# Reordering the row-maximum slots of a two-pass attention: left and right halves of a query tile side by side

## The chip, the cores and the metric

The kernel runs on one core of a Trainium2 chip. The metric is device time of one execution in microseconds; the median of three executions is compared. A difference under 0.3% is about what a measurement of this kernel cannot tell from no change.

## The reference

A sandwich of layers on 4096 tokens (2 sequences of 2048) of width 256: a feed-forward layer with 4-bit rounding, a state-space scan, the feed-forward layer again, a mixture of experts, causal attention, the experts again. Only attention is touched by the change. Cut to what matters:

```
qkv = x @ W_qkv                                  # 16 heads of 64
q, k = apply_rope(q), apply_rope(k)
dots = einsum('bhid,bhjd->bhij', q, k) * scale
dots = where(causal, -max, dots)                 # n = 2048 keys
attn = softmax(dots, axis=-1)
out = einsum('bhij,bhjd->bhid', attn, v)
```

## The kernel before

`attention_heads` works on pairs of heads: 8 pairs of each of the two sequences, a stream of 16 pairs. The softmax takes two passes. The first pass ("peek") multiplies queries by keys once only to find each query's row maximum. The second pass (`scores`) computes the scores again with the maximum subtracted, takes the exponential on ACT twice (full and high half, L2220 and L2222), the low half on DVE (`low_part`, L2255), and multiplies by the values (`weigh`, L2157 to L2161).

The work of a pair is a *turn* of `STEPS` = 40 steps, v = 0 to 39, 20 for each of its two heads. The program order in each step is, on PE: `scores(v)`, `weigh(v-2)`, one peek slot, perhaps one side job; on DVE: `low_part(v-1)`, `take(v-2)`, `maximum` of the peek slot, the side job's part. Engines take their own instructions strictly in this order, and wait for each other by semaphores.

Peeks run ahead of scores by `LEAD` = 24 steps: step v of turn t does slot s = v + 24 of pair t while v is under 16, and slot s = v - 16 of pair t + 1 from v = 16 on. So head 0 of the next pair has its slots n = 0 to 19 at v = 16 to 35; head 1 has its slots at v = 36 to 39 and, in the next turn, v = 0 to 15. There is one peek area of 1024 columns in PSUM, so a peek's matmuls (L2110, a mask matmul L2113 where the diagonal is in it) wait for the reduce of the peek before (L2282 on DVE).

A slot covers up to 1024 keys (8 blocks of 128) of one tile of 128 queries. Query tiles 0 to 7 need one pass ("whole"). Tiles 8 to 15 need two: `left`, keys 0 to 1023, 8 blocks without a mask, and `right`, the rest up to the diagonal, 1 to 8 blocks. The right parts of tiles 8 and 9, and of 10 and 11, share a slot. Before, the slots of a head are n = 0, 1 (wholes of tiles 0 to 3, two to a slot), n = 2 to 5 (wholes 4 to 7), n = 6 to 13 (lefts 8 to 15), n = 14, 15 (rights 8+9, 10+11), n = 16 to 19 (rights 12 to 15).

Queries and keys of the next pair are made meanwhile, in 8 side jobs ("qk", 0 to 7: queries of chunk 1, keys of chunk 1, queries of chunk 2, and so on; a chunk is 512 tokens, 4 tiles). Their projections are at v = 0, 3, 6, 9, 12, 15, 18, 21 of a turn (table `SIDE`). Each goes: projection on PE, copy by ACT into a ring of two buffers (`raw`, L2198; it waits until the job two before has been rotated), four half-crossing DMAs on SP (L1967), five instructions on POOL (`rotate`, L1880 to L1887), then the stacking DMAs on SP: four for queries (L1904, L1905), six for keys (L1907, L1908, L1909). SP issues `cross(i+1)` ahead of `stack(i)`, and the weights of the pair after next (L1942) after `stack(5)`. This path is used in turns 0 to 14, 15 times in all; for the first pair DVE does the rotations ahead of all peeks. The side jobs at v = 22, 23, 24 and 28 project the values.

The waits of a head-0 peek for its operands come from `chunks_needed`: queries and keys are waited for separately, each when the first slot needs a new chunk. This gives: chunk 1 of both at n = 0 (v = 16), chunk 2 of both at n = 2 (v = 18), queries 3 at n = 6 (v = 22), queries 4 at n = 10 (v = 26), keys 3 at n = 14 (v = 30), keys 4 at n = 16 (v = 32). A count on `stacked[1]` is reached when all six DMAs of a keys chunk have landed.

Of the kernel before, what the change touches and what calls it, by code (L numbers as in the profile page):

```python
# [29 lines left out]
GRP = 512  # L30
NG = TOK // GRP
GT = GRP // P
# [49 lines left out]
def wait_unless_first(eng, sem, value):  # L82

    if isinstance(value, int) and value <= 0:
        return
    eng.wait_ge(sem, value)
# [1386 lines left out]
QT = SEQ // P  # L1473
SPAN = 1024
SB = SPAN // P
# [224 lines left out]
def slots_of_head():  # L1700


    whole = lambda i, base: (i, i, base, 0, i + 1, True)
    left = lambda i: (i, i, 0, 0, SB, False)
    right = lambda i, base: (i, QT + i - SB, base, SB, i + 1 - SB, True)
    slots = [[whole(0, 0), whole(1, GRP)], [whole(2, 0), whole(3, GRP)]] + [[whole(i, 0)] for i in range(4, SB)]
    slots += [[left(i)] for i in range(SB, QT)]
    slots += [[right(i, 0), right(i + 1, GRP)] for i in range(SB, SB + GT, 2)]
    return slots + [[right(i, 0)] for i in range(SB + GT, QT)]


def chunks_needed():

    queries, keys = [0], [0]
    for slot in slots_of_head():
        queries.append(max(queries[-1], max(i // GT + 1 for i, *_ in slot)))
        keys.append(max(keys[-1], max((first + nb - 1) // GT + 1 for _, _, _, first, nb, _ in slot)))
    return queries, keys


def pieces_of_head():


    pieces = []
    for Q in range(CH):
        pieces += [(Q, [(k, 0, 0), (k + 1, GRP, 0)]) for k in range(0, Q * GT, 2)]
        pieces += [(Q, [(Q * GT, 0, 0), (Q * GT + 1, GRP, 1)]), (Q, [(Q * GT + 2, 0, 2), (Q * GT + 3, 2 * P, 3)])]
    return pieces


SLOTS, PIECES_S = slots_of_head(), pieces_of_head()
Q_CHUNKS, K_CHUNKS = chunks_needed()
NH = len(PIECES_S)
assert len(SLOTS) == NH
STEPS = 2 * NH
# [67 lines left out]
def attention_heads(nc, ident, dram, rope, xh, xl, unit, per_unit, soft, acc, x_parked, acc_parked, name):  # L1803
# [4 lines left out]
    with ExitStack() as ctx:  # L1808
# [32 lines left out]
        crossed_over, stacked, shifted = ([sem(f"{n}{r}") for r in range(2)]  # L1841
                                          for n in ("crossed_over", "stacked", "shifted"))
# [16 lines left out]
        slot = lambda p, s: p * STEPS + s  # L1859
# [3 lines left out]
        q_count = lambda p, n: (p * CH + n) * Q_STACKS * 16  # L1863
        k_count = lambda p, n: (p * CH + n) * K_STACKS * 16
# [152 lines left out]
        def _(pe):  # L2017
# [3 lines left out]
            def turn(t, b, kind, done):  # L2021
                for v in range(STEPS):
                    if has_piece(kind, v):
                        scores(t, b, v, kind)
                    if v >= 2 and has_piece(kind, v - 2) or v < 2 and has_piece(kind, -1):
                        weigh(t, b, v - 2)
                    peek_at = slot_at(kind, v)
                    if peek_at:
                        peek(t, b, kind, *peek_at)
                    job = side_job(kind, v)  # L2030
                    if job:
                        side(t, b, *job)
# [60 lines left out]
            def peek(t, b, kind, rel, s):  # L2093

                p, h, n = t + rel, s // NH, s % NH
                at = (b if rel == 0 else 1 - b) * SEQ
                if h == 0 and Q_CHUNKS[n + 1] > Q_CHUNKS[n]:
                    pe.wait_ge(stacked[0], q_count(p, Q_CHUNKS[n + 1]))
                if h == 0 and K_CHUNKS[n + 1] > K_CHUNKS[n]:
                    pe.wait_ge(stacked[1], k_count(p, K_CHUNKS[n + 1]))  # L2100
                wait_unless_first(pe, maxed, slot(p, s - len(peek_banks) + 1 if kind == BEFORE else s))
                bank = peek_bank(kind, s)
                for i, _, base, first, nb, diagonal in SLOTS[n]:
                    mine = q_both[h][:, at + i * P:at + (i + 1) * P]
                    for c in range(0, nb, GT):
                        width = min(GT, nb - c) * P
                        masked = diagonal and c + GT >= nb
                        keys = slice(at + (first + c) * P, at + (first + c) * P + width)
                        out = bank[:, base + c * P:base + c * P + width]
                        last = pe.matmul(out, mine, k_twice[h][:, keys], start=True, stop=not masked)  # L2110
                    if diagonal:
                        end = base + nb * P
                        last = pe.matmul(bank[:, end - P:end], ident16[:, :], mask16[:, :], start=False, stop=True)  # L2113
                last.then_inc(peeked, 1)
# [369 lines left out]
```

## Time and profile before

| | |
|---|---|
| three runs | 4961.9, 4975.44, 4977.32 us; median 4975.44 us |
| the profiled execution | 4961.9 us, span 4960.3 us |
| busy in the span | PE 74%, DVE 75%, ACT 52%, POOL 48% |
| attention's peeks | 2677 to 4403 us of the span |
| one turn of attention (turn 3) | 108.6 us |

The span is the stretch that the profile records; 1.6 us of the run's time lie outside it. PE is the matmul engine, PEld its weight loads, SPq the DMA-issuing queue of SP. In rows with a bracket, it gives the engine's idle time ahead of the row and what ended it. A landing is the moment at which a DMA's data and semaphore are there.

### The profile page before, as it was taken

What the parts mean: (1) busy time and instruction counts of PE and PEld (TensorE: products, weight loads), DVE (VectorE), ACT (ScalarE), POOL (GpSimd) and SP (SyncE); (2) the same over time, 40 slices, a digit from 0 to 9 for tenths busy, and PEclk for the clock granted to TensorE, in tenths of its full rate; (3) what the DMA queues carried; (4) which work ended last, traced back from release to release, by engine and by line L of the source; (5) the groups of instructions that cost most, each with busy time, mean ns of one, the idle gap of its engine ahead of it and who ended that gap; (6) DMA issues with size and microseconds to landing.
All of it is one profiled execution on the core that took longest, in us unless ns stands there. A gap on an engine that the chain in (4) does not pass through costs nothing. (4 is left out here: it accounts for less than half of the span.)

```text
span 4960.3 us, 84705 instructions
## 1 busy us (share of the span) xinstructions
PE 3653.6 (74%) x28907; PEld 2574.3 (52%) x28907; DVE 3715.6 (75%) x4463; ACT 2571.2 (52%) x4134; POOL 2373.9 (48%) x1532
## 2 busy tenths in 40 slices
PE   2997545555555559966945998999989999985495
PEld 1664224444343436655832665666656666664484
DVE  6993589999999989960056998999989899975101
ACT  1222456666666642221312777777767777774131
POOL 0220268888888852202022676665656676600202
PEclk9999877777777779967967999999999999996697
DMA  2000000011000100023632222222222222202254
GB/s 87 0 0 4 7 22 30 30 30 30 30 30 29 31 33 0 0 71 126 190 113 74 54 58 53 59 55 66 55 63 54 54 57 56 54 14 89 81 186 151
DMA packets 236314, 276.23 MB, mean 56 GB/s; under 512 B 63820, under 2 KB 183557, under 8 KB 234561
## 3 DMA queue, kind: packets, MB, share of 16 engines
q1 hardware_dynamic: 223056, 244.85, 18.1%
q0 software_dynamic: 8704, 24.35, 1.4%
q8 instruction: 192, 3.15, 0.3%
q10 hardware_dynamic: 4224, 2.76, 0.3%
q14 instruction: 138, 1.12, 0.1%
HBM read 152.60 MB, written 36.04 MB: 38 GB/s over the span
## 5 line engine op out<-in xcount | busy, mean ns | idle before, releaser
L2255 DVE TENSOR_TENSOR att_b_prob_low<-att_b_prob,att_b_prob_high 128x1024 f16<-128x1024 f32 (+2 forms) x640 | 794.8, 1242 | 63.9 <-ACT att_b_prob_high L2222 61.1
L2220 ACT ACTIVATE att_b_prob<-att_b_score,att_soft 128x1024 f32<-128x1024 f32 (+2 forms) x640 | 633.4, 990 | 218.4 <-PE att_b_score L2133 141.6
L2282 DVE TENSOR_REDUCE att_b_neg_max<-att_b_peek 128x1 f32<-128x1024 f32 (+2 forms) x749 | 666.9, 903 | 47.1 <-PE att_b_peek L2113 31.2
L1030 PE MATMUL mix_scan_hT<-ident,mix_scan_h 128*128 128x128 f32 x1024 | 248.4, 389 | 535.0 <-DVE mix_scan_h L978 500.2
L2222 ACT ACTIVATE att_b_prob_high<-att_b_score,att_soft 128x1024 f16<-128x1024 f32 (+2 forms) x640 | 630.4, 985 | 11.7 <-PE att_b_o L2161 6.6
L1030 PEld LDWEIGHTS mix_scan_hT<-ident,mix_scan_h 128*128 128x128 f32 x1024 | 171.0, 196 | 649.9 <-DVE mix_scan_h L978 442.7
L2157 PE MATMUL att_b_o<-att_b_vh,att_b_prob_high 128*128 128x65 f16 x4352 | 461.8, 195 | 40.1 <-DVE att_b_prob_low L2255 29.3
L2157 PEld LDWEIGHTS att_b_o<-att_b_vh,att_b_prob_high 128*128 128x128 f16 x4352 | 400.8, 98 | 129.7 <-DVE att_b_prob_low L2255 75.9
L2131 PE MATMUL att_b_score<-att_b_q_both,att_b_k_twice 128*128 128x512 f16 (+3 forms) x1280 | 445.6, 348 | 28.7 <-ACT att_b_prob_high L2222 18.5
L2161 PE MATMUL att_b_o<-att_b_vh,att_b_prob_low 128*128 128x65 f16 x4352 | 460.9, 194 | 0.0
L2159 PE MATMUL att_b_o<-att_b_vl,att_b_prob_high 128*128 128x64 f16 x4352 | 460.3, 193 | 0.0
L2133 PE MATMUL att_b_score<-att_b_q_shift,att_b_k_low 65*128 65x512 f16 (+3 forms) x1280 | 441.3, 349 | 0.0
L1422 DVE TENSOR_TENSOR moe_exp_y<-moe_exp_y_ps,moe_b 128x256 f32<-128x256 f32 x64 | 24.2, 420 | 553.3 <-PE moe_exp_y_ps L1370 553.3
L963 DVE RECIPROCAL mix_scan_inv<-mix_scan_inv 128x512 f32<-128x512 f32 x128 | 426.2, 3329 | 13.1 <-POOL mix_scan_inv L840 13.1
L2159 PEld LDWEIGHTS att_b_o<-att_b_vl,att_b_prob_high 128*128 128x128 f16 x4352 | 398.7, 98 | 33.6 <-issue 0.3
L1041 PE MATMUL mix_scan_yT<-mix_scan_hcT,ident 128*128 128x256 f32 x1024 | 414.0, 549 | 0.1
L197 POOL TENSOR_TENSOR ffn_q<-ffn_y,ffn_scale 128x704 f32<-128x704 f32 (+1 forms) x128 | 127.9, 1016 | 597.2 <-DVE ffn_y L191 597.2
L1880 POOL TENSOR_TENSOR att_b_raw<-att_b_raw,att_b_cos 128x512 f32<-128x512 f32 x120 | 182.1, 1517 | 465.4 <-DMA att_b_crossed<-att_b_raw 465.2
L2161 PEld LDWEIGHTS att_b_o<-att_b_vh,att_b_prob_low 128*128 128x128 f16 x4352 | 398.1, 97 | 0.0
L2110 PE MATMUL att_b_peek<-att_b_k_twice,att_b_q_both 128*128 128x512 f16 (+1 forms) x1248 | 345.6, 353 | 42.0 <-DVE att_b_neg_max L2282 33.1
L859 POOL TENSOR_TENSOR mix_scan_dub<-mix_scan_factor,mix_scan_inv 128x1024 f32<-128x1024 f32 x128 | 301.3, 2354 | 38.6 <-POOL mix_scan_inv L855 38.4
L978 DVE TENSOR_TENSOR_SCAN mix_scan_h<-mix_scan_a,mix_scan_state,mix_scan_dub 128x512 f32<-128x512 f32 x256 | 313.1, 1262 | 1.4 <-POOL mix_scan_dub L859 1.4
(344 smaller groups left out, 9513.4 us busy)
## 6 DMA issues: line engine op xcount, KB each, us to landing
moe_w<-in_L_ffn_W_dram SPq DMA_DIRECT2D x64, 1024.0 KB, 8.2
mix_scan_b_row<-mix_b_rows SPq DMA_DIRECT2D x128, 256.0 KB, 3.1
att_b_crossed<-att_b_raw SPq DMA_DIRECT2D x512, 64.0 KB, 2.0
att_b_q_both<-att_b_halves SPq DMA_DIRECT2D x240, 64.0 KB, 2.0
att_b_k_twice<-att_b_halves SPq DMA_DIRECT2D x240, 64.0 KB, 2.0
moe_slots_in<-moe_route_zero SPq DMA_DIRECT2D x2, 4096.0 KB, 14.6
moe_exp_x<-moe_slots_in SPq DMA_DIRECT2D x32, 256.0 KB, 4.5
moe_slots_out<-moe_exp_y POOLq DMA_DIRECT2D x32, 256.0 KB, 6.4
```

What stands on the lines that cost most here:

```text
L963: dve.reciprocal(one, one).then_inc(inverse_ready, 1)
L1030: last = pe.transpose(hT_ps[:, j * D + m * P:j * D + (m + 1) * P], hs[:, b * W + m * GRP + t * P:b * W + m * GRP + (t + 1) * P], ident[:, :])
L1041: last = pe.matmul(yT_ps[half][:, j * D:(j + 1) * D], ident[:, :], hcT[:, b * W + t * D:b * W + (t + 1) * D], start=(n == 0 and j == 0), s ...
L2131: pe.matmul(out, k_twice[h][:, keys], q_both[h][:, b * SEQ + queries.start:b * SEQ + queries.stop], start=True, stop=False)
L2133: last = pe.matmul(out, k_low[h][0:HEAD + 1, keys], q_shift[h][0:HEAD + 1, queries], start=False, stop=not diagonal)
L2157: pe.matmul(out, prob_high[:, at], v_cols[:, s, 0:HEAD + 1], start=first, stop=False, skip_group_check=True)
L2159: pe.matmul(out_v, prob_high[:, at], vl[:, s * HEAD:(s + 1) * HEAD], start=False, stop=False, skip_group_check=True)
L2161: last = pe.matmul(out, prob_low[:, at], v_cols[:, s, 0:HEAD + 1], start=False, stop=final, skip_group_check=True)
L2220: act.activation(prob[:, at:at + width], score[m % 2][:, 0:width], ACT.Exp, scale=soft[:, 0:1])
L2222: act.activation(prob_high[:, at:at + width], score[m % 2][:, 0:width], ACT.Exp, scale=soft[:, 0:1])\
L2255: dve.tensor_tensor(prob_low[:, at:at + width], prob[:, at:at + width], prob_high[:, at:at + width], ALU.subtract).then_inc(low_ready, 1)
L2282: last = dve.tensor_reduce(neg_max[:, first + col:first + col + 1], peek_bank(kind, s)[:, base:base + nb * P], AX.X, ALU.max, negate=True)
```

## The change

The slots of a head come in another order, and the waits for operands are computed in another way. The new order from n = 6 is: left 8, left 9, rights 8+9, left 10, left 11, rights 10+11, left 12, right 12, left 13, right 13, left 14, right 14, left 15, right 15. The number of slots (20) and the work in each are as before. `chunks_needed` goes; a head-0 peek now waits for queries and keys of the same chunk together, when the highest query tile of its slot is in a new chunk: chunk 1 at n = 0, chunk 2 at n = 2, chunk 3 at n = 6 (v = 22), chunk 4 at n = 12 (v = 28).

```diff
--- before.py
+++ after.py
@@ -1704,18 +1704,11 @@
     left = lambda i: (i, i, 0, 0, SB, False)
     right = lambda i, base: (i, QT + i - SB, base, SB, i + 1 - SB, True)
     slots = [[whole(0, 0), whole(1, GRP)], [whole(2, 0), whole(3, GRP)]] + [[whole(i, 0)] for i in range(4, SB)]
-    slots += [[left(i)] for i in range(SB, QT)]
-    slots += [[right(i, 0), right(i + 1, GRP)] for i in range(SB, SB + GT, 2)]
-    return slots + [[right(i, 0)] for i in range(SB + GT, QT)]
-
-
-def chunks_needed():
-
-    queries, keys = [0], [0]
-    for slot in slots_of_head():
-        queries.append(max(queries[-1], max(i // GT + 1 for i, *_ in slot)))
-        keys.append(max(keys[-1], max((first + nb - 1) // GT + 1 for _, _, _, first, nb, _ in slot)))
-    return queries, keys
+    for i in range(SB, SB + GT, 2):
+        slots += [[left(i)], [left(i + 1)], [right(i, 0), right(i + 1, GRP)]]
+    for i in range(SB + GT, QT):
+        slots += [[left(i)], [right(i, 0)]]
+    return slots
 
 
 def pieces_of_head():
@@ -1729,7 +1722,6 @@
 
 
 SLOTS, PIECES_S = slots_of_head(), pieces_of_head()
-Q_CHUNKS, K_CHUNKS = chunks_needed()
 NH = len(PIECES_S)
 assert len(SLOTS) == NH
 STEPS = 2 * NH
@@ -2094,10 +2086,10 @@
 
                 p, h, n = t + rel, s // NH, s % NH
                 at = (b if rel == 0 else 1 - b) * SEQ
-                if h == 0 and Q_CHUNKS[n + 1] > Q_CHUNKS[n]:
-                    pe.wait_ge(stacked[0], q_count(p, Q_CHUNKS[n + 1]))
-                if h == 0 and K_CHUNKS[n + 1] > K_CHUNKS[n]:
-                    pe.wait_ge(stacked[1], k_count(p, K_CHUNKS[n + 1]))
+                top = max(i for i, *_ in SLOTS[n])
+                if h == 0 and (n == 0 or top // GT > max(i for i, *_ in SLOTS[n - 1]) // GT):
+                    pe.wait_ge(stacked[0], q_count(p, top // GT + 1))
+                    pe.wait_ge(stacked[1], k_count(p, top // GT + 1))
                 wait_unless_first(pe, maxed, slot(p, s - len(peek_banks) + 1 if kind == BEFORE else s))
                 bank = peek_bank(kind, s)
                 for i, _, base, first, nb, diagonal in SLOTS[n]:
```

## Rows read from the trace of the kernel before

**Rows 1.** Page, part 1: busy time, share of the span and instructions of each engine.

```profile
PE 3653.6 (74%) x28907; PEld 2574.3 (52%) x28907; DVE 3715.6 (75%) x4463; ACT 2571.2 (52%) x4134; POOL 2373.9 (48%) x1532
```

**Rows 2.** Busy time by stretch: turn 3 by v = 16-21, 22-27, 28-35; then turn 2.

```profile
core 0: us, PE busy (x) PEld busy (x) DVE busy (x) ACT busy (x) POOL busy (x), PEclk, DMA share, GB/s
3082.30:3099.00 16.70, 15.12 (x216) 10.10 (x215) 14.91 (x20) 10.83 (x14) 15.92 (x10) 1.00 0.33 72
3099.00:3119.60 20.60, 19.72 (x264) 14.07 (x261) 18.31 (x22) 16.27 (x19) 15.60 (x11) 1.00 0.28 66
3119.60:3138.40 18.80, 18.17 (x247) 12.71 (x245) 18.73 (x24) 15.32 (x18) 7.02 (x5) 1.00 0.20 44
...
2967.40:3082.30 114.90, 103.57 (x1315) 69.25 (x1314) 99.35 (x120) 82.06 (x97) 71.59 (x46) 0.99 0.24 53
```

**Rows 3.** Timeline of SP's queue in turn 3: start, duration, then the DMA issued.

```profile
3102.76 0.60 SPq L1909 DMA_DIRECT2D att_b_k_low<-att_b_halves  x1
...
3105.24 2.46 SPq L1967 DMA_DIRECT2D att_b_crossed<-att_b_raw  x4
...
3122.36 0.60 SPq L1909 DMA_DIRECT2D att_b_k_low<-att_b_halves  x1
```

**Rows 4.** The same two last stacking DMAs in turn 0 and in turn 14.

```profile
2768.67 0.60 SPq L1909 DMA_DIRECT2D att_b_k_low<-att_b_halves  x1
...
2787.82 0.60 SPq L1909 DMA_DIRECT2D att_b_k_low<-att_b_halves  x1
...
4323.02 0.60 SPq L1909 DMA_DIRECT2D att_b_k_low<-att_b_halves  x1
...
4341.64 0.60 SPq L1909 DMA_DIRECT2D att_b_k_low<-att_b_halves  x1
```

**Rows 5.** Line L1909 as a whole: time from issue to landing.

```profile
DMA to landing us min/median/max: 2.0/2.0/3.7
```

**Rows 6.** Timeline of DVE: reduces of slots 6 and 12, turns 0, 3, 14; a 640-wide one.

```profile
2765.89 1.22 DVE L2282 TENSOR_REDUCE att_b_neg_max<-att_b_peek 128x1 f32<-128x1024 f32 x1
...
2786.20 1.22 DVE L2282 TENSOR_REDUCE att_b_neg_max<-att_b_peek 128x1 f32<-128x1024 f32 x1
...
3099.63 1.22 DVE L2282 TENSOR_REDUCE att_b_neg_max<-att_b_peek 128x1 f32<-128x1024 f32 x1
...
3119.65 1.21 DVE L2282 TENSOR_REDUCE att_b_neg_max<-att_b_peek 128x1 f32<-128x1024 f32 x1
...
3130.50 0.81 DVE L2282 TENSOR_REDUCE att_b_neg_max<-att_b_peek 128x1 f32<-128x640 f32 x1
...
4320.23 1.22 DVE L2282 TENSOR_REDUCE att_b_neg_max<-att_b_peek 128x1 f32<-128x1024 f32 x1
...
4339.90 1.22 DVE L2282 TENSOR_REDUCE att_b_neg_max<-att_b_peek 128x1 f32<-128x1024 f32 x1
```

**Rows 7.** Timeline of all engines at v = 22 of turn 3.

```profile
3098.99 0.59 PE L2110 MATMUL att_b_peek<-att_b_k_twice,att_b_q_both 128*128 128x512 f16 x2
...
3099.38 0.59 ACT L2198 COPY att_b_raw<-att_b_side 128x512 f32<-128x512 f32 x1 [3.25 <-POOL att_b_halves L1887]
...
3100.02 0.23 PE L2068 MATMUL att_b_side<-att_b_wh,att_xh 128*128 128x128 f16 x1 [0.44 <-ACT att_b_raw L2198]
...
3102.50 0.69 DVE L2299 TENSOR_TENSOR att_b_vl<-att_b_side,att_b_vh 128x512 f16<-128x512 f32 x1 [1.65 <-ACT att_b_vh L2204]
```

**Rows 8.** Timeline of POOL in turn 3: first of job 0, last of job 5, first of job 7.

```profile
3047.18 1.27 POOL L1880 TENSOR_TENSOR att_b_raw<-att_b_raw,att_b_cos 128x512 f32<-128x512 f32 x1 [34.22 <-DMA att_b_crossed<-att_b_raw]
...
3098.14 1.16 POOL L1887 TENSOR_TENSOR att_b_halves<-att_b_raw,att_b_halves 128x512 f16<-128x512 f32 x1
...
3110.35 1.68 POOL L1880 TENSOR_TENSOR att_b_raw<-att_b_raw,att_b_cos 128x512 f32<-128x512 f32 x1 [3.27 <-DMA att_b_crossed<-att_b_raw]
```

**Rows 9.** Busy time by stretch around a gap in PE's work, late in turn 2.

```profile
3032.00:3035.70 3.70, 0.05 (x1) 0.00 (x0) 1.10 (x2) 0.29 (x1) 0.00 (x0) 1.00 0.40 80
3037.00:3040.00 3.00, 3.00 (x22) 1.60 (x20) 1.16 (x2) 1.83 (x2) 0.00 (x0) 0.50 0.01 3
3040.50:3045.00 4.50, 4.45 (x56) 2.75 (x55) 3.97 (x6) 3.64 (x5) 0.00 (x0) 1.00 0.27 61
```

**Rows 10.** Waits from 3655 to 3700 us (turn 8): longest wait of DVE.

```profile
DVE att_acc L2314 <- DMA att_acc_parked<-att_acc: 15.2, 1, 15.2
```

## The prediction

> **What bounds the kernel now.** I read the page's busy shares first: no engine is above 75% of the whole span [rows 1], so the question is what bounds attention, the only stage touched. Then busy time by stretch, cut at the steps of one turn. Turn 3 takes 108.6 us (3082.3 to 3190.9). In its steps v = 22 to 35 DVE works 18.31 of 20.60 us and then 18.73 of 18.80 us, PE 19.72 and 18.17 us [rows 2]. So there is no room in the last third of a turn: what arrives late there ends late. Then the timelines of POOL and SP, for the other resource. POOL rotates jobs 0 to 5 from 3047.18 to 3099.30 (its last row's start and length), 52.1 us or 8.7 us a job, without a pause that matters, while PE projects a job only every three steps. ACT's copy of job 7 has to wait 3.25 us for the end of job 5 (the ring has two buffers), and PE's next side job behind it waits 0.44 us [rows 7, 8]. So from v = 0 to v = 22 a turn goes at POOL's pace, and from there on at DVE's with PE close behind. The kernel before meets the point where they change over with the keys of chunk 3 still in the making, and doesn't need them until v = 30.
>
> **The change part by part.** *The slots' work.* Number, widths, matmuls, masks and reduces per head are the same; only their place differs. Cost of the reorder itself: up to v = 21, nothing, since POOL's pace covers it (if that cover were gone, the steps would be DVE's, with the same sum). From n = 12 on, head 0 has 52 blocks before and 58 after (8+5+8+6+8+7+8+8). A reduce of 8 blocks takes 1.22 us, of 5 blocks 0.81 us [rows 6], so a block is 0.14 us and 6 blocks are 0.8 us moved from ahead of v = 28 to behind it. By itself that is zero in sum; it matters only because of the waits below.
>
> *The wait at v = 22 (n = 6).* Before it needs queries 3 alone; now keys 3 too, job 5, which POOL ends at 3099.30 and whose last stacking DMA is issued at 3102.76 [rows 3]. The landing is 2.0 us after issue [rows 5], so 3104.8. PE starts that peek at 3098.99 now [rows 7]. PE would stand still for 5.8 us. Behind it on PE stand values job 0, `scores(23)`, `weigh(21)`; ACT runs out of scores after step 22, DVE waits with `maximum`. The reduce that starts at 3099.63 would start at 3104.8 + 0.6 (the peek's matmuls) = 3105.4, 5.7 us later. The first and the last of the 15 turns say the same: landing 2770.7 and 4325.0, so reduces at 2771.3 and 4325.6 against 2765.89 and 4320.23, 5.4 us each [rows 4, 6]. It is not accidental: both moments are set by the end of job 5. Over the 15 turns I found 5.4 to 6.6 us, mean 5.6.
> Not all of it is lost. Before, the side job behind that peek waited for ACT anyway and its DVE part began 2.87 us after the reduce, with 1.65 us idle ahead of it [rows 6, 7]; after a stall ACT has nothing left to do and the same chain takes about 2.0 us. That gives back 0.9: 4.7 us.
>
> *The clock.* The nearest row to a TensorE stall of this length is the gap late in turn 2: PE did nothing for 3.7 us, and the granted clock was then 0.50 (1.2 GHz, the lower level) from 3037 to 3040 with PE busy all of the time, and 1.00 again after [rows 9]. The low stretch lasts between 3.0 and 4.8 us (3035.7 to 3040.5 at most) and costs half its length in PE's work, 1.5 to 2.4 us; I take 1.7. I add it: PE is nearly saturated in v = 22 to 27 (19.72 of 20.60), so it has nothing to pay with. 6.4 us. If DVE alone set the pace, this term would be zero; if pipeline refill comes on top, the gap of turn 2 gives the upper end: that turn took 114.9 us against 108.6, 6.3 us for a gap of 3.7, that is 2.6 us beyond the gap [rows 2, 9].
> The Trainium skill says in "TensorE: Matmul & The Clock Gate" (HAM oscillation — how this bites in real kernels) that waiting for data between bursts puts the array back to half rate, so that each burst begins cold. By that rule the stall costs more than its length, 6.4 us a turn; without it 4.7. The trace of the gap agrees.
>
> *The wait at v = 28 (n = 12).* Before, queries 4 were needed at v = 26 and keys 4 only at v = 32; now both at v = 28. Job 7 starts at 3110.35, held by its crossing DMAs, which SP issues at 3105.24 behind the stacking of job 5 and three weight loads [rows 3, 8]. None of these wait for PE, so the first stall doesn't move them. The last stacking DMA of keys 4 is issued at 3122.36, landing 3124.4, reduce of slot 12 at the earliest 3125.0; before it started at 3119.65, so 5.3 us. Turns 0 and 14: 2789.8 and 4343.6, against 2786.20 and 4339.90, 4.2 and 4.3 us [rows 3, 4, 6]. Mean over 14 turns 4.3 (3.3 to 5.8). DVE already comes there 6.4 - 0.8 = 5.6 us late, so this second wait mostly finds its keys there. Without the clock term it comes 3.9 us late and the second wait sets 4.3. In either case it is a floor: a turn loses at least 4.3 + 0.8 = 5.1 us from there, less what DVE's slack absorbs, so I take 4.6 as lowest.
>
> *Sum of a turn.* 6.4 us at v = 22, minus 0.8 at v = 28 and plus 0.8 behind it: 6.4. The next turn's job 0 is projected at its v = 0, so POOL starts later by as much and finds the same situation: the loss comes again in each turn. That is so in 14 of 15 turns. In turn 8 DVE waits 15.2 us at v = 26 for the parked sums [rows 10]; that DMA stands in SP's queue behind POOL's last stacks, not behind PE, so it ends when it did, and the stall goes into that wait. There only work moved behind v = 26 counts, 5 blocks, 0.7 us. The first pair's peeks (turn before 0) find all operands ready: nothing.
>
> *Waits that go.* The wait for queries 4 moves from v = 26 to 28: it was small, and DVE comes late anyway. Nothing is gained.
>
> Total: 14 x 6.4 + 0.7 = 90 us on the profiled execution's 4961.9 = 5052. That execution is the fastest of three and 13.5 us below their median; from the median it is 5066. I predict 5060.
>
> **The rivals.** *The floor (rival A).* The clock doesn't fall or PE's loss is hidden, and slack eats part: 4.6 us a turn, 14 x 4.6 + 1 = 65, so 5027 to 5040. For it: DVE is only 0.9 busy in v = 22 to 27. Against: the row of the gap.
> *The dear stall (rival B).* PE's gap costs as in turn 2, 2.6 us beyond its length, 5.8 + 2.6 = 8.4 us: 118 us, 5080 to 5095. For it: that row. Against: there PE stopped before `scores`, so ACT and DVE had a chain to refill; here it stops at the peek, with `scores` done.
> *Faster (rival C).* Light slots are now spread between heavy ones. If the idle time of DVE in the POOL-paced part (14.91 of 16.70 us busy in v = 16 to 21 [rows 2]; 1.8 us) came from uneven slots, and if keys 3 were in time, each turn would gain about 1.8 us, 14 x 1.8 = 25, 4937 to 4950. It decides from the point at which job 5 ends 5.8 us earlier, about 7.7 us a job in place of 8.7. The Trainium skill ("GPSIMD Engine Reference", Specifications) has GpSimd share its SBUF interfaces with VectorE instructions of two SBUF inputs; by it POOL would speed up where `low_part` is thinned out, but `low_part` stays in its step. The trace shows no cause by which jobs 0 to 5, all ahead of the first stall, would be quicker.
> *The wait is hidden anyway (rival D).* Within 0.3%. It needs the peek at v = 22 to be reached after the landing; in the first, the fourth and the last turn it is reached 5.4 to 5.8 us before.
>
> **How the numbers follow.** Forecast 0.70, A 0.14, B 0.11, C 0.02, D 0.03. Only C is faster; D alone is no change; the rest is slower. The range reaches from A to B: 5025 to 5095; it leaves out C and D and the ends of A and B, about 0.1.
>
> **What would show it.** Right: in 14 of 15 turns PE idle 5 to 6 us ahead of a peek (L2110) at v = 22, put down to a stacking DMA; a clock of 0.5 just after it; turns of about 115 us; POOL's wait for crossings longer by about 6 us a turn, its jobs unchanged; turn 8 nearly as long as it was; a second wait at v = 28 that is short. Wrong if the peek at n = 6 doesn't wait, if most of the idle time sits at v = 28, or if turns grow by much less than PE's stall, which would mean that DVE was ahead in slack that the stretches don't show.

## The result and the profile after

The changed kernel takes 5061.77 us (median of four runs, 5059.96 to 5062.34), the kernel before 4976.38 us (four runs, 4961.9 to 4981.36): 85.4 us more, ratio 1.0174, 95% interval 1.0158 to 1.019. Slower, clear of the measurement.

The profiled execution took 5068.41 us with a span of 5066.7. The page's numbers of instructions are those of [rows 1]: no engine has more to do. PE's busy time is 44 us longer, 25 us of it in attention, where its clock was lower (rows below).

```profile
PE 3697.3 (73%) x28907; PEld 2605.5 (51%) x28907; DVE 3704.5 (73%) x4463; ACT 2570.4 (51%) x4134; POOL 2389.1 (47%) x1532
```

The span is 106.4 us longer, but 17 us of that lie ahead of attention, where nothing was changed: this execution was 7 us above the median of its kernel, the one shown of before 14 us below its own. Another 3.7 us lie behind attention. Cut at the first and the last peek, busy time by stretch gives attention's part. First the kernel before, then the changed one:

```profile
2677.00:4403.30 1726.30, 1588.75 (x20188) 1061.99 (x20186) 1569.08 (x1872) 1265.93 (x1473) 1085.86 (x675) 0.98 0.24 54
```

```profile
2694.00:4506.00 1812.00, 1613.54 (x20182) 1082.95 (x20180) 1559.99 (x1872) 1265.33 (x1474) 1101.63 (x675) 0.96 0.23 52
```

1812.0 against 1726.3 us: 85.7 us, the whole difference of the medians. The clock granted to PE fell from 0.98 to 0.96 of full speed.

The same view of turn 3, cut at the same steps as [rows 2] (v = 16 to 21, 22 to 27, 28 to 35), and then the whole of the turn:

```profile
3117.30:3134.00 16.70, 15.12 (x215) 10.10 (x213) 14.95 (x19) 10.76 (x14) 15.92 (x10) 1.00 0.33 72
3134.00:3160.10 26.10, 20.52 (x262) 15.52 (x260) 17.39 (x24) 16.20 (x19) 14.73 (x11) 0.87 0.36 83
3160.10:3179.00 18.90, 18.29 (x249) 12.69 (x247) 18.39 (x23) 15.39 (x19) 8.31 (x5) 1.00 0.01 2
3117.30:3231.50 114.20, 103.36 (x1311) 69.97 (x1310) 99.42 (x121) 82.16 (x96) 73.72 (x46) 0.96 0.24 52
```

The first stretch is 16.7 us as before, the third 18.9 against 18.8. All of it is in the second: 26.1 us against 20.6, with the clock at 0.87 and not 1.00.

What stands at the head of the second stretch is in the timeline of PE in the changed kernel; L2102 is the peek's matmul (L2110 before). Turns 0, 3 and 14:

```profile
2786.79 1.01 PE L2102 MATMUL att_b_peek<-att_b_k_twice,att_b_q_both 128*128 128x512 f16 x2 [5.45 <-issue]
...
3139.47 0.60 PE L2102 MATMUL att_b_peek<-att_b_k_twice,att_b_q_both 128*128 128x512 f16 x1 [5.38 <-DMA att_b_k_low<-att_b_halves]
...
4421.57 1.01 PE L2102 MATMUL att_b_peek<-att_b_k_twice,att_b_q_both 128*128 128x512 f16 x2 [5.35 <-issue]
```

The timelines of SP's queue and of DVE show why. The last stacking DMAs of keys 3 and keys 4 in turn 3, and the reduces of slots 6 and 12 (L1901 and L2274 answer to L1909 and L2282):

```profile
3137.35 0.60 SPq L1901 DMA_DIRECT2D att_b_k_low<-att_b_halves  x1
...
3156.26 0.60 SPq L1901 DMA_DIRECT2D att_b_k_low<-att_b_halves  x1
```

```profile
3140.53 1.23 DVE L2274 TENSOR_REDUCE att_b_neg_max<-att_b_peek 128x1 f32<-128x1024 f32 x1 [5.89 <-PE att_b_peek L2102]
...
3160.10 1.22 DVE L2274 TENSOR_REDUCE att_b_neg_max<-att_b_peek 128x1 f32<-128x1024 f32 x1
```

Keys 3 are issued at 3137.35 and landed 2 us later, at 3139.35; the peek starts at 3139.47. Where the page says "issue" in the other two turns it is the same wait: the landing was there 0.1 to 0.2 us earlier, so the profile names no releaser. Counted from the cut of the turn (3117.3 us, 3082.3 before: the end of the reduce of v = 15), the keys land as before: keys 3 at 22.1 us (22.5 before), keys 4 at 41.0 (42.1). The reduce of slot 6 moved from 17.3 to 23.2 us, that of slot 12 from 37.3 to 42.8. Keys 4 are there 1.8 us ahead of that reduce; in none of the 15 turns does PE stand idle for them at v = 28.

The clock after the stall, busy time by stretch in turn 3 (the first stretch is the stall itself):

```profile
3134.00:3139.40 5.40, 0.09 (x3) 0.00 (x0) 0.64 (x1) 2.61 (x3) 5.17 (x5) 0.71 0.35 77
3139.50:3142.50 3.00, 3.00 (x23) 2.45 (x24) 1.23 (x1) 0.00 (x0) 1.61 (x2) 0.50 0.69 183
3142.50:3145.50 3.00, 3.00 (x39) 2.21 (x37) 1.79 (x3) 2.06 (x3) 0.65 (x1) 0.91 0.42 92
3145.50:3150.00 4.50, 4.48 (x83) 3.86 (x81) 4.00 (x8) 3.58 (x6) 4.42 (x3) 1.00 0.11 23
```

PE restarts at 1.2 GHz, as after the gap in [rows 9], and so it does in all 15 turns: the clock stays at 0.50 for 2.8 to 5.9 us from the start of the peek, 4.3 on average. Turn 8 took 126.7 us against 126.8, since the wait of [rows 10] shrank by what the stall took:

```profile
DVE att_acc L2306 <- DMA att_acc_parked<-att_acc: 8.6, 1, 8.6
```

The other 13 turns that can be measured from v = 15 to v = 15 took 116.0 us on average against 109.8: 6.2 us each. (The last stall, in turn 14, is the fourteenth to be paid; there the reduce of v = 15 to the next one took 108.6 against 102.6.)

### The profile page after: what moved, and what is told of

It reads as the page before. It is cut to its first block and busy times, and to the rows that moved or that the text cites. A ratio compares the mean times of both kernels' runs of the same rounds, so it can differ in the third digit from the quotient of the medians.

```text
span 5066.7 us, 84689 instructions
## 1 busy us (share of the span) xinstructions
PE 3697.3 (73%) x28907; PEld 2605.5 (51%) x28907; DVE 3704.5 (73%) x4463; ACT 2570.4 (51%) x4134; POOL 2389.1 (47%) x1532
## 5 line engine op out<-in xcount | busy, mean ns | idle before, releaser
L2247 DVE TENSOR_TENSOR att_b_prob_low<-att_b_prob,att_b_prob_high 128x1024 f16<-128x1024 f32 (+2 forms) x640 | 780.4, 1220 | 64.0 <-ACT att_b_prob_high L2214 55.2
L2274 DVE TENSOR_REDUCE att_b_neg_max<-att_b_peek 128x1 f32<-128x1024 f32 (+1 forms) x748 | 667.8, 906 | 143.1 <-PE att_b_peek L2102 115.8
L2102 PE MATMUL att_b_peek<-att_b_k_twice,att_b_q_both 128*128 128x512 f16 (+1 forms) x1248 | 351.9, 359 | 119.0 <-DMA att_b_k_low<-att_b_halves 47.0
L1872 POOL TENSOR_TENSOR att_b_raw<-att_b_raw,att_b_cos 128x512 f32<-128x512 f32 x120 | 194.4, 1620 | 443.7 <-DMA att_b_crossed<-att_b_raw 443.7
```

The source lines that it names most:

```text
L2247: dve.tensor_tensor(prob_low[:, at:at + width], prob[:, at:at + width], prob_high[:, at:at + width], ALU.subtract).then_inc(low_ready, 1)
L2274: last = dve.tensor_reduce(neg_max[:, first + col:first + col + 1], peek_bank(kind, s)[:, base:base + nb * P], AX.X, ALU.max, negate=True)
```

## The experiments

"Before" in each is the kernel before, run on the same chip beside it.

**The first wait alone.** Old order, one wait earlier:

```diff
 Q_CHUNKS, K_CHUNKS = chunks_needed()
+K_CHUNKS = [max(k, 3) if n > SB - 2 else k for n, k in enumerate(K_CHUNKS)]
```

> The old order of slots, and the old waits but for one: keys 3 are already waited for at n = 6 (v = 22), keys 4 only at n = 16 (v = 32). My theory (the stall at v = 22 sets the loss, 4.7 us of it waiting and 1.7 us the lower clock behind it): 14 x 6.4 = 90 us over before, as much as the whole change, 1.7 to 1.9 per cent. Rival 1 (the clock costs nothing because PE has slack; the second wait at v = 28 sets the loss): 14 x 4.7 = 66 us, 1.3 per cent. Rival 2 (the mixing of left and right slots costs something of its own): clearly less than the whole change.

5063.69 us against 4978.21, ratio 1.0164 (1.015 to 1.0178): 85.5 us, the loss of the whole change, though no slot is moved and keys 4 are not waited for until v = 32. PE's longest waits in this kernel, in total, times, and the longest:

```profile
PE att_b_peek L2111 <- DMA att_b_k_low<-att_b_halves: 45.9, 11, 6.2
PE att_b_peek L2111 <- issue: 37.9, 7, 5.5
```

In the kernel before the first of these is 2.2 us in all. So the wait at v = 22 is enough to explain the time; the second wait and the order aren't needed for it.

**The new way of waiting in the old order.**

```diff
-                if h == 0 and (n == 0 or top // GT > max(i for i, *_ in SLOTS[n - 1]) // GT):
+                if h == 0 and (n == 0 or top // GT > max(i for slot in SLOTS[:n] for i, *_ in slot) // GT):
```

(on the changed kernel, with `slots_of_head` as before.)

> The old order of slots with the new way of waiting: queries and keys together, chunk 3 at n = 6 (v = 22), chunk 4 at n = 10 (v = 26). My theory (a peek waits for the landing of keys 4, 41.3 us after v = 15 on average, and its reduce began at 30.8 us there, so 11.1 us late): 11 to 13 us a turn, the upper end with a second low-clock stretch, in 14 turns 155 to 180 us over before, 3.1 to 3.6 per cent, so more than the whole change. Rival (what costs is the new order, the waits are hidden): under 20 us.

5137.34 us, ratio 1.032 (1.0305 to 1.0336): 159 us, 11.4 a turn. Peeks wait for keys 102.5 us in 26 pieces and 38.0 in 7 more:

```profile
PE att_b_peek L2100 <- DMA att_b_k_low<-att_b_halves: 102.5, 26, 5.6
PE att_b_peek L2100 <- issue: 38.0, 7, 5.6
```

Both joined waits in the old order cost nearly twice the change. The new order, which moves the second one from v = 26 to v = 28, makes it milder.

**The new order with exact waits.** Here `slots_of_head` is the changed one, and `chunks_needed` and its waits stay.

> The new order of slots with the old, exact waits: keys 3 at n = 8 (v = 24), queries 4 at n = 12 (v = 28), keys 4 at n = 13 (v = 29). My theory (order by itself is free, keys 3 are there by v = 24, and only keys 4 are late at v = 29: landing 41.9 us with the matmuls, the reduce otherwise due at 39.5): 2.4 + 0.8 = 3.2 us a turn, 14 turns 45 us, 0.9 per cent over before, half of the change. PE idle about 3 us at that peek; if the clock falls there too, up to 70 us. Rival (the stall comes with the order whatever the waits): as the whole change, 86 us.

5011.35 us, ratio 1.0067 (1.0051 to 1.0082): 33 us, 2.4 a turn, somewhat under the 45 forecast. Keys 3 are there by v = 24; the reduce of slot 6 is at 17.3 us again. The peek at v = 29 waits for keys 4. Its rows in turns 3 and 7, and the clock in the stall and behind it, first in turn 3 and then in turn 7:

```profile
3145.14 0.44 PE L2112 MATMUL att_b_peek<-att_b_k_twice,att_b_q_both 128*128 128x512 f16 x2 [2.83 <-DMA att_b_k_low<-att_b_halves]
...
3590.22 0.52 PE L2112 MATMUL att_b_peek<-att_b_k_twice,att_b_q_both 128*128 128x512 f16 x2 [2.83 <-DMA att_b_k_low<-att_b_halves]
```

```profile
3142.30:3145.10 2.80, 0.01 (x1) 1.00 0.53 114
3145.20:3148.20 3.00, 3.00 (x41) 1.00 0.46 108
3148.20:3151.20 3.00, 3.00 (x41) 1.00 0.02 5
...
3587.40:3590.20 2.80, 0.00 (x0) 1.00 0.53 114
3590.40:3593.40 3.00, 3.00 (x17) 0.51 0.43 101
3594.00:3597.00 3.00, 3.00 (x52) 1.00 0.00 0
```

Two stalls of the same 2.83 us ended differently: in turn 3 the clock stayed up, in turn 7 it fell to 1.2 GHz. Over before, turn 3 is 2.6 us longer and turn 7 3.8. Of the seven stalls of 2.4 to 3.2 us in this run six were followed by 3.0 to 3.4 us at 1.2 GHz; the three of 1.4 to 1.7 us were not. So the 33 us hold a share for the clock too, which no run separates.

The rest of the 85 us, some 52, comes only with joining the waits, which asks for keys 3 two slots and for keys 4 one slot before a slot reads them: left 8 and left 9 read keys 0 to 1023, chunks 1 and 2, left 12 no more.

**Filling the stall in the changed kernel.**

```diff
+                fill = h == 0 and n == SB - 2 and kind != BEFORE
+                if fill:
+                    wait_unless_first(pe, maxed, slot(p, s))
+                    now = b * SEQ
+                    for c in range(24):
+                        cols = slice(now + c % GT * GRP, now + (c % GT + 1) * GRP)
+                        pe.matmul(peek_ps[:, c % 2 * GRP:(c % 2 + 1) * GRP], q_both[h][:, now:now + P],
+                                  k_twice[h][:, cols], start=True, stop=True)
```

> The changed kernel, with 24 matmuls of 512 columns added on PE ahead of the wait at n = 6 (v = 22), into the peek area, whose result the peek overwrites. They take about 5.2 us, in which PE would stand still. My theory (the lower clock after the stall costs 1.7 us a turn): the clock stays at 1.00 after v = 22 and the time falls by up to 14 x 1.3 = 18 us against the changed kernel (the second wait at v = 28 is a floor 0.5 to 1.2 us lower), about 1.3 to 1.4 per cent over before. Rival (the clock stretch is covered by slack): as the changed kernel, 1.7 per cent over before, or a little slower, as the fill overruns the stall.

5038.97 us, ratio 1.0119 (1.0104 to 1.0135): 60.8 us over before and 23 under the changed kernel, by giving PE more to do; up to 18 had been expected. The timeline has the filling in the place of the stall, and the clock stays up:

```profile
3125.59 5.34 PE L2096 MATMUL att_b_peek<-att_b_k_twice,att_b_q_both 128*128 128x512 f16 x24
...
3131.06 0.60 PE L2110 MATMUL att_b_peek<-att_b_k_twice,att_b_q_both 128*128 128x512 f16 x2
```

```profile
3125.50:3131.00 5.50, 5.43 (x33) 1.00 0.34 75
3131.00:3134.00 3.00, 2.94 (x40) 1.00 0.63 177
3134.00:3137.00 3.00, 3.00 (x50) 1.00 0.49 109
```

The reduce of slot 12 comes at 41.2 to 41.9 us in all turns but 8 and 14, and in 7 of the 15 PE now stands idle for keys 4 at v = 28, for 0.25 to 1.0 us: the second wait begins to show.

**The same filling with the first wait alone**, where no second wait can be a floor.

> The old order with keys 3 waited for at v = 22 and keys 4 at v = 32 (the run of the first wait alone), with the 24 filling matmuls ahead of that wait. There is no second wait here that could be a floor. My theory (waiting 4.7 us, the clock 1.7): 14 x 4.7 = 66 us over before, 20 to 25 us under the run without the filling. Rival (the filled changed kernel was held up only by its second wait, and the wait at v = 22 costs less): under 50 us over before.

5033.0 us against 4977.68, ratio 1.0113 (1.0097 to 1.0128): 55.3 us, or 3.9 a turn, and 30.7 us under the run without filling, 2.2 a turn. Busy time from 2800 to 4400 us, first in the run without the filling and then in this one, shows the clock at 0.96 and 0.99:

```profile
2800.00:4400.00 1600.00, 1434.65 (x18037) 970.44 (x18036) 1395.56 (x1650) 1132.12 (x1318) 981.36 (x613) 0.96 0.23 53
```

```profile
2800.00:4400.00 1600.00, 1490.93 (x18654) 992.58 (x18653) 1406.12 (x1673) 1147.88 (x1340) 995.12 (x630) 0.99 0.24 54
```

The filling ends 0.1 to 1.2 us ahead of the landing of keys 3 in every turn, so it delays no peek. The waiting is dearer than the rival's 50 us and cheaper than my 66; the clock is dearer than my 1.7.

**A shorter rotation, before and after the change.** A probe of POOL's pace; the product with the sines is left out on 448 of 512 columns, so the kernel leaves most of the rotation incomplete.

```diff
-            c.link(eng.tensor_tensor(crossed[:, ring], crossed[:, ring], sin[:, at], ALU.mult))
+            part, of = slice(r * GRP, r * GRP + 64), slice(i // 2 * GRP, i // 2 * GRP + 64)
+            c.link(eng.tensor_tensor(crossed[:, part], crossed[:, part], sin[:, of], ALU.mult))
```

> The kernel before, with one of POOL's five instructions of a rotation (the product with the sines, L1882, 1.7 us on average) done on 64 of its 512 columns, so the rotation of queries and keys is left incomplete. Each job is about 1.4 us shorter. My theory (a turn goes at POOL's pace from v = 0 to 22): ACT's wait for job 5 ahead of its copy of job 7 goes, DVE's 7 us of idle time in a turn shrink by 3 to 6, so 45 to 90 us faster than before, 4890 to 4935. Rival (POOL's pace is a symptom, PE and DVE set the time themselves): within 15 us of before.

4899.51 us, ratio 0.9843 (0.9827 to 0.9858): 78 us faster, though POOL is idle for a third of each turn. Not all of it need be POOL's pace: on the page DVE's busy time is 23 us less (3692.3 against 3715.6) for the same instructions, 15 of them on its 640 low parts (1218 ns on average against 1242). Some 55 us remain, 3.7 a turn, that are waiting that went. So POOL's pace does set the time of a turn's first half. ACT's waits for POOL went from 150.5 us to

```profile
ACT att_b_raw L2199 <- POOL att_b_halves L1888: 30.6, 24, 2.0
```

> The changed kernel with the same shortened rotation (the product with the sines on 64 of 512 columns). Keys 3 land about 8 us earlier counted from v = 0. My theory (the whole loss of the change is the wait for keys, the order is free): 0 to 20 us above the short rotation in the order before, no PE idle time of over 2 us at v = 22. Rival (the new order has a cost of its own): as far above it as the change is above before, 86 us, with no stall in sight.

4957.91 us, ratio 0.9961 (0.9948 to 0.9974), 58 us above the short rotation in the old order. My number was wrong, and so was the sight of no stall. The row of PE in turn 3 (over the 15 turns the stall is 1.9 to 5.2 us):

```profile
3106.41 1.03 PE L2103 MATMUL att_b_peek<-att_b_k_twice,att_b_q_both 128*128 128x512 f16 x2 [3.73 <-DMA att_b_k_low<-att_b_halves]
```

I had moved the keys and left the peek where it was. But PE gets to v = 22 by POOL's pace too, so a quicker POOL brings the peek forward as well (PE's side jobs wait for ACT's copies, and these for POOL). The run shows that the two are tied; it doesn't tell order from waits.

**The new order in head 1 only.** No wait for operands hangs on head 1, so this does. `maximum` and `peek` take the slots from a list by head:

```diff
+BY_HEAD = [SLOTS, slots_of_head(1)]
...
-                for i, _, base, first, nb, diagonal in SLOTS[n]:
+                for i, _, base, first, nb, diagonal in BY_HEAD[h][n]:
```

> The kernel before with the new order of slots in head 1 of each pair only; head 0, whose peeks alone wait for operands, keeps the old order and the old waits. My theory (mixing left and right slots is free by itself, neither dearer nor better balanced): within 0.3 per cent of before. Rival (the order has a price of its own, which the runs so far could have hidden under the waits): 1 to 3 us a turn in each head, 15 to 45 us slower.

4980.56 us against 4977.68 (11 and 21 runs), ratio 1.0006 (0.9997 to 1.0015). No difference: in head 1 mixing lefts and rights is free, and evens nothing out either.

**Towards a faster kernel: three side jobs moved**, on the kernel before.

```diff
-        ... 16: ("mrow", 1, 0), 18: ("qk", 6, 1), 21: ("qk", 7, 1),
-        22: ("v", 0, 1), ...
+        ... 16: ("mrow", 1, 0), 19: ("qk", 6, 1), 21: ("v", 0, 1),
+        22: ("qk", 7, 1), ...
```

> The kernel before with three side jobs moved: job 6 from v = 18 to 19, job 7 from v = 21 to 22, values job 0 from v = 22 to 21. ACT's copy of job 7, which waits 3.25 us for POOL, comes a step later. By my theory the turn then meets the next late thing, queries 4 (job 6) at v = 26, which POOL ends as before, so little is won: 0 to 25 us faster. Rival (the copy's wait is what the turn loses): 15 x 2.5 = 38 us or more faster.

4976.37 us, ratio 0.9995 (0.9985 to 1.0005): nothing. ACT's waits for POOL halved, from 150.5 to 73.9 us, and peeks now wait for queries 4 at v = 26:

```profile
PE att_b_peek L2110 <- DMA att_b_q_both<-att_b_halves: 26.0, 15, 2.4
```

**Queries 4 ahead of keys 3**, with these moves. The kind and chunk of a job come from a list, and the last chunk of each kind gets a semaphore of its own (`stacked_last`); core of the edit:

```diff
+JOBS = [(0, 0), (1, 0), (0, 1), (1, 1), (0, 2), (0, 3), (1, 2), (1, 3)]
...
-                        tokens = slice(c * SEQ + i // 2 * GRP, c * SEQ + (i // 2 + 1) * GRP)
-                        cols = slice((i % 2 * KD + c) * PAIR, (i % 2 * KD + c + 1) * PAIR)
+                        which, chunk = JOBS[i]
+                        tokens = slice(c * SEQ + chunk * GRP, c * SEQ + (chunk + 1) * GRP)
+                        cols = slice((which * KD + c) * PAIR, (which * KD + c + 1) * PAIR)
```

> The kernel before with the same moves, and with the jobs in another order: queries 4 ahead of keys 3 (jobs 5 and 6 swap what they make), with waits of their own for the last chunks. Old order of slots. Then queries 4 land 8 us earlier against v = 26, keys 3 8 us later against v = 30. By my theory the tightest of all is then queries 3 at v = 22, with 2.8 us to spare: up to 15 x 2.5 = 38 us faster than before, 4940 to 4965. Rival (nothing before v = 26 was waiting for queries 4): as with the later copies alone.

4948.01 us against 4977.78, ratio 0.9945 (0.9932 to 0.9959): 30 us faster than before, 114 us faster than the change. It beats both. One turn from v = 15 to v = 15, busy time by stretch, first in the kernel before and then here:

```profile
3299.30:3407.50 108.20, 102.59 (x1319) 69.19 (x1318) 101.14 (x120) 82.41 (x97) 72.65 (x46) 1.00 0.25 55
```

```profile
3306.10:3412.70 106.60, 101.60 (x1319) 69.35 (x1318) 99.83 (x120) 82.79 (x97) 72.27 (x46) 1.00 0.25 56
```

Mean of 13 turns 108.0 us against 109.8.

**The job order alone**, with the side jobs at their old steps.

> The run with queries 4 ahead of keys 3, but with the side jobs at their old steps (job 6 at v = 18, job 7 at v = 21, values job 0 at v = 22). With the moves it was 30 us faster than before; the moves alone gave nothing. My theory (two late things stand one behind the other, ACT's copy of job 7 at v = 21 and queries 4 at v = 26, and only both together give time): 0 to 10 us faster than before. Rival (the job order alone does it): 25 to 30 us faster.

4977.84 us against 4977.68, ratio 0.9999 (0.999 to 1.0008). Neither edit gives anything alone, both give 30 us. ACT's waits for POOL, in the run with the moves alone and then in this one:

```profile
ACT att_b_raw L2198 <- POOL att_b_halves L1887: 73.9, 48, 3.1
```

```profile
ACT att_b_raw L2220 <- POOL att_b_halves L1900: 142.0, 68, 3.4
```

In the run with both edits they are 73.9 us too, and peeks wait for operands 0.5 us in sum (1.4 with the job order alone; 26.0 for queries 4 and 3.2 for keys with the moves alone). So each edit alone leaves the wait that the other one takes away.

## Why the prediction was right, and where its terms were off

The time was forecast at 5060 and came at 5062, and the mechanism is the one named; several terms of the sum and one of the signs missed. Step by step:

*What bounds a turn* (POOL's pace to v = 22): right. The short rotation shows it with 78 us, at least some 55 of them by the pace, the largest gain of all runs, from an engine that is 48% busy.

*The wait at v = 22*: right in place and nearly in length. The forecast was a stall of 5.4 to 5.8 us ahead of the peek; turns 0, 3 and 14 have 5.45, 5.38 and 5.35, and all 15 turns 5.35 to 5.62. (With the landings as the trace of before has them, and not 2.0 us after each issue, the forecast's means of 5.6 and 4.3 us would have been 5.8 and 4.5.) The first wait alone gives the whole loss.

*What of it stays*: off. I gave back 0.9 of 5.6 us and kept 4.7; measured is 3.9 a turn (the filled first wait, 55.3 / 14). In that run the reduce of slot 12 is mostly some 4.3 us late, so 1.3 or so of the stall is won back between v = 22 and 28; the rest, some 0.4, goes later in the turn and I can't place it.

*The clock*: right in kind, too small. 1.7 us forecast, 2.2 measured (30.7 / 14). The row of PE's gap [rows 9] gave 1.5 to 2.4, and I took the lower part of it. The changed kernel's own clock says 2.1: half of the 4.3 us at 1.2 GHz behind a stall. The two misses have opposite signs: 3.9 + 2.2 = 6.1 for 4.7 + 1.7 = 6.4. The total is 85.4 / 14 = 6.1 a turn. That the forecast came within 2 us is partly luck: from the median before, my 90 us give 5066, and 5060 came of a base chosen between 4962 and 4975. The Trainium skill says in "TensorE: Matmul & The Clock Gate" (HAM oscillation — how this bites in real kernels) that a wait for data between bursts of matmuls puts the array back to half rate, so that the next burst starts cold. The trace agrees, with 0.50 behind the stall in all 15 turns; the filling shows what it costs: more matmuls, less time.

*The second wait, at v = 28*: right: in the changed kernel PE never stands idle there, and without it (first wait alone) the time is the same. It lies close below: with the stall filled, PE is held there in 7 turns, and the changed kernel comes 6 us above the filled first wait (5039 against 5033), 0.4 us a turn. These two runs differ in the order of slots too, so that the 6 us are the second wait's is argued, not shown.

*The moved blocks, 0.8 us from ahead of v = 28 to behind it*: missed. The stretch from v = 28 to 35 should have grown by it and grew by 0.1 us in turn 3, and DVE was busy for 18.39 us in it against 18.73 [rows 2] with six blocks more to reduce; from the reduce of v = 28 to that of v = 36 it is 20.0 us on average in both kernels. DVE's low parts at v = 29 and 30 show what paid for it. Turn 3, DVE and POOL, first before and then changed:

```profile
3123.75 1.80 DVE L2255 TENSOR_TENSOR att_b_prob_low<-att_b_prob,att_b_prob_high 128x1024 f16<-128x1024 f32 x1
...
3126.60 1.85 DVE L2255 TENSOR_TENSOR att_b_prob_low<-att_b_prob,att_b_prob_high 128x896 f16<-128x896 f32 x1
```

```profile
3123.64 2.13 POOL L2010 TENSOR_SCALAR att_b_wh<-att_b_w_pair 128x768 f16<-128x768 f32 x1 [0.16 <-POOL att_b_w_pair L2005]
```

```profile
3164.01 1.21 DVE L2247 TENSOR_TENSOR att_b_prob_low<-att_b_prob,att_b_prob_high 128x1024 f16<-128x1024 f32 x1
...
3166.87 1.08 DVE L2247 TENSOR_TENSOR att_b_prob_low<-att_b_prob,att_b_prob_high 128x896 f16<-128x896 f32 x1
```

```profile
3164.30 2.90 POOL L2002 TENSOR_SCALAR att_b_wh<-att_b_w_pair 128x768 f16<-128x768 f32 x1 [0.16 <-POOL att_b_w_pair L1997]
```

Before, the low part of v = 29 starts 0.11 us behind POOL's instruction on the weights and takes 1.80 us; in the changed kernel it starts 0.29 us ahead of it and takes 1.21, while POOL's takes 2.90 in place of 2.13. Over the turns the two low parts take 2.3 us against 3.6, which is more than the 0.8 us of the moved blocks. It goes with the order: in the run of the first wait alone, with the old order, they take 3.6 us as before. That the start ahead of POOL's makes the difference is argued from these rows; no run moves it alone.

*Turn 8*: right, 126.7 us against 126.8; 14 turns pay.

*POOL's wait for crossings*, one of the signs: missed. It was to grow by 6 us a turn and fell, from 465.2 to 443.7 us in all. What grew is POOL's wait for PE ahead of the weights, 84 us in all or 6 a turn; it stands behind `rotate` of job 7 (before, then changed):

```profile
POOL att_b_w_pair L2005 <- PE att_b_side L2070: 52.6, 14, 21.0
```

```profile
POOL att_b_w_pair L1997 <- PE att_b_side L2062: 136.5, 14, 21.1
```

*The rivals.* The floor (A) is what the filled kernels show, 5033 and 5039, in its interval of 5027 to 5040: had the clock not fallen, A would have been the result. The dear stall (B) didn't come. The reason given against it, that `scores` stands ahead of the stalled peek and leaves ACT and DVE less to refill, fits, but no run tests it. The faster case (C) failed at both its conditions; mixing slots gains nothing in head 1, and a quicker POOL brings the peek forward too, so "7.7 us a job" wouldn't have hidden the wait, as the short rotation after the change shows. My point of decision there was wrong. The hidden wait (D) is excluded by every trace.

## What to carry to other kernels

Before a consumer is moved ahead, or two waits are joined into one, write down for each operand when it lands and when it is asked for, counted from a fixed step; here one table of eight jobs tells all the waits, and joining "queries" and "keys" asked for keys 3 two slots before any slot reads them. Where the consumer's arrival is itself paced by the producer, making the producer quicker didn't remove the wait here (1.9 to 5.2 us of it were left); making things in the order in which they are needed took away the 26 us of waiting for queries 4. Two late things that stand one behind the other give nothing until both are mended.

## What the runs showed of the hardware

Behind each of 15 TensorE stalls of 5.4 us the clock stood at 1.2 GHz for 2.8 to 5.9 us, which cost 2.2 us a stall more than the waiting. Two stalls of 2.83 us in one program ended differently, one at 2.4 GHz and one at 1.2 GHz for 3.4 us. Twenty-four useless matmuls in the stall made the kernel 23 to 31 us faster.

A DVE instruction with two inputs in SBUF (128x1024) took 1.80 us where POOL's began 0.11 us ahead of it and 1.21 us where it began first; POOL's then took 2.90 us and not 2.13.
